# Decoder layer on one core: affinities built from linear parts, the last attention step ahead of slot 0, and the row work of a slot on ScalarE

**Profiler page.** One profiled execution on the slowest core, in us unless ns is written; L12 is line 12 of the kernel. 1 busy time (PEld: TensorE's weight loads), 2 busy tenths in 40 slices (PEclk: granted clock), 3 DMA queues, 4 the chain that ended last, 5 costly groups with the idle time before them and its releaser, 6 DMA issues.

```text
span 643.3 us, 13251 instructions
## 1 busy us (share of the span) xinstructions
PE 566.3 (88%) x3790; PEld 502.9 (78%) x3790; DVE 518.8 (81%) x1205; ACT 417.0 (65%) x898; POOL 283.4 (44%) x275
## 2 busy tenths in 40 slices
PE   5968899998999777799957987999999999999992
PEld 4656677766766656678847987999999999999992
DVE  3769999999998876888853587889888898888883
ACT  4688887887877733667532265576776767767671
POOL 3103141340421534465772728457464554655631
PEclk8999999999999797899977898899999999999997
DMA  9700000000000000497467236456566565565700
GB/s 296 229 2 1 0 2 1 0 0 0 1 1 1 1 17 0 134 292 234 130 215 267 97 96 217 168 166 226 182 189 218 178 218 175 200 198 171 233 15 1
DMA packets 43740, 76.71 MB, mean 119 GB/s; under 512 B 3279, under 2 KB 31184, under 8 KB 43572
## 3 DMA queue, kind: packets, MB, share of 16 engines
q1 hardware_dynamic: 40020, 66.66, 32.4%
q0 software_dynamic: 3408, 8.53, 3.6%
q10 hardware_dynamic: 272, 1.05, 0.4%
HBM read 66.62 MB, written 10.52 MB: 120 GB/s over the span
## 4 chain that ended last, share of the span: by engine, by line
PE 54%; DVE 16%; ACT 12%; issue 9%; POOL 5%; DMA 2%; DVEq 1%; ACTq 0%; POOLq 0%; SPq 0%
PE bank L857 19%; PE bank L646 6%; PE bank L884 5%; PE bank L886 5%; PE bank L885 5%; PE bank L589 4%; DVE xc L1190 3%; POOL expert_rows L475 3%; PE bank L592 2%; ACT xnA L930 2%; ACT sp L961 2%; ACT sp L956 2%; DVE uu L1211 2%; DVE yv L1215 1%; PE bank L638 1%
## 5 line engine op out<-in xcount | busy, mean ns | idle before, releaser
L857 PE MATMUL bank<-arena,w 128*128 128x128 f32 x1248 | 148.2, 278 | 3.1 <-DVE arena L1572 3.1
L857 PEld LDWEIGHTS bank<-arena,w 128*128 128x128 f32 x1248 | 144.8, 194 | 4.0 <-issue 3.6
L1106 ACT ACTIVATE arena<-bank,lane_sb 128x128 f32<-128x128 f32 x234 | 68.9, 367 | 74.9 <-PE bank L857 73.7
L429 POOL TENSOR_TENSOR yv<-yv,gz 128x512 f32<-128x512 f32 x32 | 53.2, 1671 | 141.5 <-DVE yv L1215 141.5
L1595 DVE TENSOR_TENSOR w_lo<-w_sb,w_hi 128x1024 fp32r<-128x1024 f32 x78 | 97.6, 1253 | 1.5 <-ACT w_hi L1122 0.6
L884 PE MATMUL bank<-w_hi,hT_hi 128*128 128x256 f32 x312 | 93.5, 300 | 2.2 <-DVE arena L1602 1.7
L886 PE MATMUL bank<-w_hi,hT_lo 128*128 128x256 f32 x312 | 90.2, 289 | 0.0
L885 PE MATMUL bank<-w_lo,hT_hi 128*128 128x256 f32 x312 | 90.2, 289 | 0.0
L1122 ACT ACTIVATE w_hi<-w_sb 128x1024 fp32r x78 | 82.0, 1053 | 0.0
L531 POOL DMA_INDIRECT layer_out<-arena,scatter_cols x39 | 39.5, 1013 | 93.3 <-DVE arena L1610 87.5
L1190 DVE SCALAR_TENSOR_TENSOR xc<-bank,lane_sb,xc 128x508 f32<-128x508 f32 (+2 forms) x96 | 64.6, 736 | 10.1 <-ACT xc L936 9.9
(11 more groups left out here) (186 smaller groups left out, 1142.1 us busy)
## 6 DMA issues: line engine op xcount, KB each, us to landing
w<-in_w_t SPq DMA_DIRECT2D x39, 1024.0 KB, 5.3
w_sb<-in_w_t SPq DMA_DIRECT2D x8, 1024.0 KB, 7.8
x_flat<-expert_rows SPq DMA_DIRECT2D x39, 132.0 KB, 2.1
x_flat<-in_x SPq DMA_DIRECT2D x1, 3072.0 KB, 15.1
arena<-in_ctx_t SPq DMA_DIRECT2D x8, 256.0 KB, 3.0
arena<-in_ctx SPq DMA_DIRECT2D x8, 256.0 KB, 3.5
expert_rows<-arena SPq DMA_DIRECT2D x1, 1056.0 KB, 7.8
uu<-in_in_w_t ACTq DMA_DIRECT2D x1, 1024.0 KB, 6.6
```

Source lines behind the costliest of these rows:

```text
L429: nc.gpsimd.tensor_tensor(yv[:, c, :], yv[:, c, :], gz[par][:, c, :], ALU.mult) \
L857: mm = matmul(hidden_bank(par, half)[:, f * P:(f + 1) * P], w1_now[k][:, d * F + at:d * F + at + P], xT_d[:, d, :], start=(d == 0), stop=( ...
L1106: act_(hT_d[:, f, :], hidden_bank(par, half)[:, f % 4 * P:(f % 4 + 1) * P], ACT.Relu, bias=L["b1"][:, bass.ds(e * KF + f, 1)]).then_inc(S[ ...
```

**Timings so far.**

| | before |
|---|---|
| device time, median of 3 | 641.78 us |
| profiled execution, its own time | 645.09 us |
| its span in the profile | 643.3 us |
| busy TensorE matmul | 566.3 us (88%) |
| busy VectorE | 518.8 us (81%) |
| busy ScalarE | 417.0 us (65%) |
| busy GpSimd | 283.4 us (44%) |
| TensorE clock granted, mean | 0.952 |

**Reference program.**

```python
def layernorm(x): return (x - mean(x)) / sqrt(var(x) + 1e-5)

# block 1: gated recurrence over the tokens of a sequence
xz = layernorm(x) @ in_proj_w.T;  x_inner, z = split(xz, 2)          # 512 + 512
x_conv = silu(causal_conv4(x_inner) + conv_b)
dt = softplus((x_conv @ x_proj_w[:16].T) @ dt_proj_w.T + dt_proj_b)
alpha = sigmoid(mean(dt, -1))                                        # one per token
h_t = alpha_t * h_(t-1) + (1 - alpha_t) * x_conv_t
x = x + ((h * D_param + x_conv) * silu(z)) @ out_proj_w.T

# block 2: attention over ctx (128 tokens x 128), one head
n = layernorm(x)
q = n @ Wq + bq;  k = ctx @ Wk + bk;  v = ctx @ Wv + bv
x = x + softmax(q @ k.T) @ v

# block 3: each token goes to one of E = 8 experts
n = layernorm(x)
aff = n @ centroids.T;  e = argmax(aff);  a = sigmoid(aff[e])
xn = layernorm(n) * ln_g[e] + ln_b[e]
h = relu(xn @ w1[e].T + b1[e])                                       # 1024
y = n + h @ w2[e].T + b2[e]
x = x + a * y + (1 - a) * n
```

**Modification.** Affinities are no longer taken from x2. TensorE multiplies the transposed normalised rows, which attention needs anyway, with nine columns: the eight centred centroids and the key bias folded into the query weights, which is the shift of the scores. A second product takes the attention part from gT with Wv folded into the centroids. VectorE scales both parts (by the standard deviation and by one over the sum of the softmax) and adds them for two groups at once. The transposes of x2 (`x2_t`), their copies (`copy_x2_t`) and `query_shift` go. ScalarE copies affinities and prefix sums out of PSUM, and takes q ahead of the next group's normalised rows. GpSimd does the bias additions one step further ahead and the second LayerNorm's power one step later. The attention of group 7 is placed around slot 0's hidden matmuls, slot 1's hidden matmuls come ahead of slot 0's `y_part`, and slots of odd number take banks 1 and 2 in place of 2 and 3. In every slot `normal` moves from GpSimd and `affine` from VectorE to ScalarE, both ahead of the rounding of h and w2.

The core of the diff:

```diff
-            return bank[4 - 2 * par + half]
+            return bank[4 - 3 * par + half]
...
+            pool.wait_ge(S["b_csum"], 1)
+            for k in range(KD):
+                nc.gpsimd.tensor_tensor(cent_c[:, k, 0:E], cent_sb[:, k, :], Rm["csum"], ALU.add).then_inc(S["b_centred"], 1)
+            nc.gpsimd.memset(Rm["hot"][:, BT * E:(BT + 1) * E], 0.0).then_inc(S["b_centred"], 1)
...
             def step_b(i):
+                if i > 0:
+                    rstd_2(i - 1)
+                if i + 2 < G:
+                    add_bv(i + 2)
                 if i + 3 < G:
                     rstd_b(i + 3)
-                if i + 1 < G:
-                    add_bv(i + 1)
-                if i == EARLY_GROUPS + 1:
-                    rstd_2(i)
                 for g in range(G):
                     if READY_AT.get(g) == i:
                         rows_out(g)
-                if i != EARLY_GROUPS + 1:
-                    rstd_2(i)
 
...
-            def normal(s, k, turn):
-                pool.wait_ge(row_in[k], 16 * turn + 16)
-                if not isinstance(s, int) or s > 1:
...
-                nc.gpsimd.tensor_scalar(xhat_d[:, k % 2, :], r[:, 0:D], r[:, RSTD + 1:RSTD + 2], r[:, NBIAS + 1:NBIAS + 2],
-                                        ALU.mult, ALU.add).then_inc(S["d_xhat"], 1)
-                pool.wait_ge(S["d_xhat"], s + 1)
-                pool.nop(nofuse=True)
-                nc.gpsimd.tensor_scalar(r[:, 0:D], r[:, 0:D], r[:, BASE_SCALE:BASE_SCALE + 1], r[:, NBIAS:NBIAS + 1],
-                                        ALU.mult, ALU.add).then_inc(S["d_base"], 1)
 
...
+            rstd_2(G - 2)
             rows_out(G - 4)
+            rows_out(G - 3)
             rstd_2(G - 1)
-            rows_out(G - 3)
-            normal(2, 2, 0)
-
-            def serve(s, k, turn, more=True):
-                if more:
-                    normal(s + AHEAD, (k + AHEAD) % RING, turn + (k + AHEAD) // RING)
-                scatter(s, k % 2)
 
             for s in range(PEEL):
-                serve(s, s % RING, s // RING)
...
-                        mm = nc.tensor.transpose(bank[k][:, j * P:(j + 1) * P],
-                                                 x_rows[:, n * GB + j, k * P:(k + 1) * P], ident[:, :])
...
+            def base_affinity(n):
+
+                for j in range(GB):
+                    for k in range(KD):
+                        mm = matmul(bank[7][:, AT_W + j * (E + 1):AT_W + (j + 1) * (E + 1)],
+                                    xnTB[:, k, j * P:(j + 1) * P], cent_c[:, k, :], start=(k == 0), stop=(k == KD - 1))
+                mm.then_inc(S["b_aff_done"], 1)
 
...
 
             def probs_t(i):
                 pe.wait_ge(S["b_probs"], GB * i + GB)
-                if i - 3 in LAST_OF:
-                    pe.wait_ge(S["r_ranked"], LAST_OF[i - 3] + 1)
+                if i == 0:
...
+            def added_affinity(i):
+
+                pe.wait_ge(S["b_gT_ready"], i + 1)
+                for j in range(GB):
+                    mm = matmul(bank[7][:, j * E:(j + 1) * E], B["gT"][:, j * P:(j + 1) * P], Lm["fold"][:, 0:E],
+                                start=True, stop=True)
+                if i + 2 >= G:
                     mm.then_inc(S["b_aff_done"], 1)
...
-                mm.then_inc(S["b_bk_row"], 1)
+            def fold_values():
+
+                for k in range(KD):
+                    matmul(bank[6][:, 0:E], wvT[:, k, :], cent_c[:, k, 0:E], start=(k == 0), stop=(k == KD - 1))
+                for k in range(KD):
+                    mm = matmul(bank[6][:, E:2 * E], bv_sb[:, k:k + 1].broadcast_to([P, P]), cent_c[:, k, 0:E],
+                                start=(k == 0), stop=(k == KD - 1))
+                mm.then_inc(S["b_fold"], 1)
...
+            pe.wait_ge(S["a_u"], KI * G)
+            base_affinity(0)
             xn_t(1)
             q_part(1)
-            pe.wait_ge(S["a_u"], KI * G)
+            pe.wait_ge(S["b_aff_copied"], 1)
+            base_affinity(1)
...
                     xn_t(i + 2)
                 g_part(i)
-                if i - 2 in LAST_OF:
-                    prefix(LAST_OF[i - 2])
-                if i > 0:
-                    x2_t(i - 1, min(i + 3, G))
+                if i + 2 < G:
+                    q_part(i + 2)
+                added_affinity(i)
                 v_part(i)
+                if i - 1 in LAST_OF:
+                    prefix(LAST_OF[i - 1])
                 if i + 2 < G:
-                    q_part(i + 2, i - 1 if i > 0 else None)
-                else:
-                    affinity(i - 1, range(GB))
+                    base_affinity(i + 2)
 
             def xT(s, k):
-                if isinstance(s, int) and s < 2:
-                    pe.wait_ge(S["b_x2T_ready"], KD * (G - 2 + 2 * s))
                 pe.wait_ge(S["d_xhat"], s + 1)
                 for d in range(KD):
                     mm = nc.tensor.transpose(bank[0][:, d * P:(d + 1) * P], xhat_d[:, k % 2, d * P:(d + 1) * P], ident[:, :])
...
                 for half in range(2):
+                    if isinstance(s, int) and s == 1 and half:
+                        pe.wait_ge(S["b_x2"], GB * (G - 1) + 2)
...
-            pe.wait_ge(S["b_centred"], KD + 1)
             for i in range(G - 1):
                 step_b(i)
+            probs_t(G - 1)
             xT(0, 0)
+            g_part(G - 1)
             hidden(0, 0, 0)
-            probs_t(G - 1)
-            x2_t(G - 2, G)
-            g_part(G - 1)
-            prefix(LAST_OF[G - 3])
+            added_affinity(G - 1)
+            xT(1, 1)
             v_part(G - 1)
-            affinity(G - 2, range(GB))
...
+            hidden(1, 1, 0)
+            prefix(len(BATCHES) - 1)
+            xT(2, 2)
             y_part(0, 0)
-            pe.wait_ge(S["b_x2T_ready"], KD * (G - 1))
-            x2_t(G - 1, G)
-            xT(1, 1)
-            pe.wait_ge(S["b_aff_copied"], G - 1)
-            affinity(G - 1, range(GB))
-            hidden(1, 1, 0)
-            xT(2, 2)
-            prefix(len(BATCHES) - 1)
...
+                act_(cent_c[:, :, E:E + 1], split(bank[7][:, 2 * C + 24:2 * C + 24 + KD], KD), ACT.Copy)
...
+            def copy_affinities(i):
+
+                act.wait_ge(S["b_aff_done"], i + 3)
+                first, last = 0 if i >= 0 else AT_W, AT_W + X_W if i + 2 < G else AT_W
+                act_(affs[:, i + 2, first:last], bank[7][:, first:last], ACT.Copy).then_inc(S["b_aff_copied"], 1)
...
+            def copy_prefix(n):
+                act.wait_ge(S["r_prefix"], n + 1)
+                if n > 0:
+                    act.wait_ge(S["r_pos"], BATCHES[n][0])
+                act_(Lm["ranked"], rank_bank(n)[:, 0:(BT + 1) * E], ACT.Copy).then_inc(S["r_prefix_copied"], 1)
...
-                if i - 2 in LAST_OF:
-                    exp_top(LAST_OF[i - 2])
                 exp_scores(i + 1)
-                if i > 0:
-                    copy_x2_t(i - 1)
+                if i + 2 < G:
+                    copy_q(i + 2)
+                if i - 1 in LAST_OF:
+                    exp_top(LAST_OF[i - 1])
+                    copy_prefix(LAST_OF[i - 1])
                 if i + 3 < G:
                     normalise(i + 3)
-                if i + 2 < G:
-                    copy_q(i + 2)
+                copy_affinities(i)
 
             for i in range(G - 1):
                 step_b(i)
+
+            def normal(s, k, turn):
+                act.wait_ge(row_in[k], 16 * turn + 16)
+                if not isinstance(s, int) or s > 1:
+                    act.wait_ge(S["d_xT_done"], s - 1)
+                r = slot_rows[:, k, :]
+                act_(xhat_d[:, k % 2, :], r[:, 0:D], ACT.Identity, scale=r[:, RSTD + 1:RSTD + 2],
+                     bias=r[:, NBIAS + 1:NBIAS + 2]).then_inc(S["d_xhat"], 1)
+                act.wait_ge(S["d_xhat"], s + 1)
+                act_(r[:, 0:D], r[:, 0:D], ACT.Identity, scale=r[:, BASE_SCALE:BASE_SCALE + 1],
+                     bias=r[:, NBIAS:NBIAS + 1]).then_inc(S["d_base"], 1)
+
+            def affine(s, e):
+                act.wait_ge(S["d_xT_done"], s + 1)
+                if not isinstance(s, int) or s > 0:
+                    act.wait_ge(S["d_h_done"], 2 * s)
+                for k in range(KD):
+                    act_(xT_d[:, k, :], bank[0][:, k * P:(k + 1) * P], ACT.Identity, scale=L["ln_g"][:, bass.ds(e + k * E, 1)],
+                         bias=L["ln_b"][:, bass.ds(e + k * E, 1)]).then_inc(S["d_xT_ready"], 1)
+
...
-            def prepare(s, par, e):
+            def prepare(s, k, turn, e, e_next=None, more=True):
+                par = k % 2
                 relu(s, par, e, 0)
                 relu(s, par, e, 1)
+                if e_next is not None:
+                    affine(s + 1, e_next)
+                if more:
+                    normal(s + 2, (k + 2) % RING, turn + (k + 2) // RING)
                 if isinstance(s, int) and s == 1:
+                    copy_prefix(LAST_OF[G - 1])
+                elif isinstance(s, int) and s == 2:
```

(176 more changed lines are left out.)

92 lines of the change are left out of this document (37 added, 55 removed).

**Outcome.** Run time went up by 9.3%.

The changed kernel took 703.81 us (median of 4 executions, 702.39 to 704.24) beside 643.34 us for the kernel before: a ratio of 1.093, with a 95% interval of 1.088 to 1.099 (the 641.78 us at the head of this document are three of these four executions of the kernel before). The forecast was 628 us, 616 to 639. The kernel became slower by 60 us where 14 us of gain were expected.

A forecast was written before the change was run, and what follows sets the result against it. Attention steps were held by TensorE and VectorE together, ended by GpSimd's early stores; slots from about 375 us were bound by TensorE. 641.8 - 7 (attention) - 9 (before slot 1) + 3 (slots) = about 628 us, range 616 to 639.

The forecast's parts named there:

- The step that failed: Slots: ScalarE's added 1.8 us fits its 1.9 us wait, just under TensorE's 6.65 us; 0.1 us over 38 slots, 3 us lost.
- The slower side: All 39 slots: ScalarE becomes the bound, over 0.45 us a slot, 17 us or more back, about 647 us; chance 0.07 for slower.
- Slot 0: Attention steps: TensorE alone would save 7 to 10 us, but GpSimd's early stores and bias additions leave about 7 us.
- The stretch from slot 0 to slot 1: Between the starts of both slots' hidden matmuls, 22.3 us: work and waits leave or move behind slot 1's, 9 us saved.
- ScalarE's amount of work: Slots: two passes of 0.59 us and two affine passes, about 1.8 us, just fit under TensorE's 6.65 us.

**Why the prediction was wrong.**

**Main cause.** The kernel became slower because of where the two row passes were put in ScalarE's program, ahead of the rounding of h and w2, and not because of what they cost. With these two passes moved behind the rounding, nothing else changed, the kernel took 627.3 us in place of 703.8. In the changed kernel a loop of waits runs once around in each slot: gate (the last reader of a row buffer, on VectorE), row load (issue to landing 2.1 us), two passes of 0.60 us, rounding on ScalarE, the rests of h and w2 on VectorE, next gate. It takes 8.9 us, and TensorE's 6.65 us of matmuls hide in it. With the gate moved ahead of a VectorE pass of 1.2 us the period fell from 8.91 to 8.09 us and the time to 668.5 us; with 0.8 us of affine work taken off ScalarE the period stayed (8.95 us) and so did the time (702.5 us), while ScalarE's longest wait for a row grew from 2.6 to 3.4 us (one execution each). With the two passes back on GpSimd the kernel took 629.6 us.

**The step that failed** is the one that priced the slots, at 0.1 us lost in each of 38 and 3 us in all, where the slots lost 2.26 us each once they ran evenly, and 77.9 us in all. The prediction compared ScalarE's added work, 1.8 us, with its idle time, 1.9 us a slot, and took the row to be there when ScalarE came to it. That is a sum of busy time. It did not ask when the row arrives. The row buffers are four; a buffer is free after the gate of its slot, which VectorE does while preparing the next one; the new passes want the row two slots ahead of its own slot. So the load was released at the very time at which ScalarE came to wait for it: in one slot of the trace ScalarE had run out of work at 532.4 us, the gate ended at 532.55, the load was issued at 532.73 and the pass began at 534.82. On GpSimd in the kernel before there was a wait for the row too, 22.2 us in all over 39 slots:

```profile
L520 POOL TENSOR_SCALAR x_flat<-x_flat 128x256 f32<-128x256 f32 x39 | 45.9, 1177 | 22.4 <-DMA x_flat<-expert_rows 22.2
```

The rounding did not stand behind it, and TensorE was busy for all of 500 to 620 us there. In ScalarE's queue it held up everything behind it.

The Trainium skill says in "TensorE: Matmul & The Clock Gate", in the table at its head, that the queues of ScalarE, VectorE and GpSimd are strict first-in first-out. The trace agrees: from 500 to 600 us ScalarE stood idle for 2.5 us a slot while the rounding of h, which needed nothing of that row, stood behind the row passes in its program. For a DMA issued by GpSimd, the Trainium skill puts the fixed cost at about 2.0 us in "DMA: Bandwidth & Descriptors", section "Anatomy of one DMA — SWDGE (gpsimd) path". The row loads here are issued by SyncE, so they do not test that figure; they took 2.1 us (median).

**The slower side** was named, with the right suspicion (the new work stands ahead of the rounding) but the wrong mechanism and size: ScalarE as the full engine, at 0.45 us a slot or more, 647 us, and a chance of 7%. It was 2.26 us a slot, with ScalarE busy for 72% of the time. The 647 us do not follow from the forecast's own terms either: 641.8 less 16 plus 17 are 643. And 0.1 us over 38 slots are 3.8 us and not 3, which moves the forecast by less than 1 us.

**What held.** The slots start earlier, as forecast: slot 1's hidden matmuls begin at 345.4 us in place of 364.5 us, 19 us sooner against 16 forecast. The split was off. Slot 0 gained 4.8 us where 7 were forecast: the last early rows took 7.1 us to land in place of 3.8, and why is not known. The stretch from slot 0 to slot 1 gained 14.3 us where 9 were forecast. ScalarE's amount of work all but fits: with the passes behind the rounding it ran at 92% and the period was 6.92 us. That is 0.27 us over TensorE's 6.65 and not the 0.1 us allowed, and about what one stop of 1.3 us in four slots, at the register loads, comes to.

**Luck.** That kernel's 627.3 us lies beside the forecast of 628, but it is another kernel than the one forecast, and two misses cancel in it. It starts slot 1 19 us sooner and not 16. From its ninth output store to the last it loses 6.1 us (201.3 us against 195.2 before), twice the 3 us forecast for all slots; but its first eight periods took 57.4 us in place of 64.5, which the forecast did not count.

**The clock** does not explain the loss. From 500 to 600 us it was granted at 0.91 in the changed kernel and at 1.00 with the gate moved ahead, and there the period was still 8.09 us. In the changed kernel it was 0.71 from one gate to the next at 405.05 and 413.95 us, and those gates are 8.90 us apart all the same.

Whether the affine pass on ScalarE is worth anything beside VectorE was not tried alone in a kernel without the loop. A fifth row buffer, which might open the loop as well, was not tried either.

**What to carry to other kernels.**

Before work is moved to an engine with free time, ask what each moved instruction waits for and what stands behind it in that engine's program. An instruction that waits for a DMA is better placed behind the work that others need; and if the load is released by that same work, a few instructions further on, the wait closes a loop whose length, not any engine's busy time, sets the period. Follow a buffer from its last reader to the load, to the new first reader, to what that one holds up, and add the durations once around: here the rows of one slot gave 8.9 us against 6.65.

**What was not expected of the hardware.**

With the two row passes behind the rounding, each round of the four-slot loop has ScalarE standing for about 1.3 us ahead of the first ReLU, at the place of its register loads, and one period of 7.7 us in four, the others 6.7. With the passes on GpSimd the program has the same loads on ScalarE, which is then busy for 81% and not 92% of the time, and no such long period is seen (6.6 to 6.8 us each from 500 to 600 us). So the loads seem to cost a slot something only where the engine has no slack to hide them; that the loads are the cause is read from their place in the trace, and no run takes them away.
